# Dividing by the softmax row sums behind the product with Wv, with paired spreads of the reciprocals

**Profiler page.** How to read it: one execution, slowest core, us unless ns; L and a number is a source line. 1 busy time by engine, 2 the same in 40 slices (tenths; PEclk the granted TensorE clock), 3 DMA queues, 4 the chain that set the end, 5 groups by cost and what they waited for, 6 DMA issues and landing times.

```text
span 219.3 us, 5317 instructions
## 1 busy us (share of the span) xinstructions
PE 204.3 (93%) x2175; PEld 154.8 (71%) x2175; DVE 127.2 (58%) x237; ACT 145.7 (66%) x252; POOL 121.9 (56%) x96
## 2 busy tenths in 40 slices
PE   0799989999999999999999999999897899999994
PEld 0665547777877778787788779865776877777762
DVE  2588877556757475337696502530669766666502
ACT  2586889978979789756477776515656976665310
POOL 2048569999999999996816992341443011111110
PEclk9999999999999999999999999999999999999999
DMA  6899999999898798799439999964000049963001
GB/s 180 319 396 436 378 190 220 190 183 180 166 197 164 135 197 165 132 161 226 93 106 385 338 217 184 368 242 190 1 3 0 3 161 341 345 201 113 3 0 48
DMA packets 68208, 41.44 MB, mean 189 GB/s; under 512 B 54604, under 2 KB 64532, under 8 KB 67860
## 3 DMA queue, kind: packets, MB, share of 16 engines
q1 hardware_dynamic: 68184, 41.10, 74.0%
HBM read 27.21 MB, written 0.26 MB: 125 GB/s over the span
## 4 chain that ended last, share of the span: by engine, by line
PE 79%; DVE 6%; ACT 4%; issue 3%; POOL 3%; DMA 2%; SPq 2%; POOLq 0%; ACTq 0%
PE ps L601 18%; PE ps L565 16%; PE ps L739 13%; PE ps L712 6%; PE ps L506 5%; PE ps L651 5%; PE ps L666 4%; DMA region_x<-region_c 2%; SPq L342 2%; PE ps L619 2%; PE ps L630 2%; PE ps L586 1%; PE ps L659 1%; PE ps L750 1%; POOL region L423 1%
## 5 line engine op out<-in xcount | busy, mean ns | idle before, releaser
L1194 DVE TENSOR_REDUCE nmax<-ps 128x1 f32<-128x1024 f32 x32 | 39.1, 1223 | 25.8 <-PE ps L565 25.8
L565 PE MATMUL ps<-region_x,region_q 128*128 128x512 f16 x192 | 46.6, 379 | 1.5 <-ACT region_p L907 1.0
L601 PE MATMUL ps<-region_t,region_c 128*128 128x128 f16 x768 | 47.6, 219 | 0.0
L601 PEld LDWEIGHTS ps<-region_t,region_c 128*128 128x128 f16 x768 | 45.3, 98 | 3.0
L907 ACT ACTIVATE region_p<-ps,nbias 128x1024 f32<-128x1024 f32 x32 | 35.9, 1120 | 14.5 <-DVE nbias L1196 14.4
L423 POOL TENSOR_TENSOR region<-region_p,region 128x1024 f16<-128x1024 f32 x19 | 40.4, 2134 | 5.2 <-ACT region L892 4.7
L565 PEld LDWEIGHTS ps<-region_x,region_q 128*128 128x128 f16 x192 | 17.2, 98 | 19.1 <-issue 2.4
L1043 DVE TENSOR_TENSOR region_t<-ps,region_t 128x512 f16<-128x512 f32 x34 | 22.1, 686 | 7.3 <-ACT region_t L851 4.7
L496 POOL TENSOR_TENSOR region_t<-region_t 68x256 f16<-68x256 f32 x7 | 4.7, 671 | 38.5 <-ACT region_t L983 38.5
L892 ACT CAST region<-region_p 128x1024 f16<-128x1024 f32 x18 | 18.8, 1046 | 0.5
L851 ACT CAST region_t<-ps 128x512 f16<-128x512 f32 x26 | 13.9, 588 | 6.9 <-PE ps L506 6.8
(11 more groups left out here) (180 smaller groups left out, 368.8 us busy)
## 6 DMA issues: line engine op xcount, KB each, us to landing
region<-in_L_ffn_w_dram SPq DMA_DIRECT2D x4, 1024.0 KB, 7.8
region_k<-in_L_ffn_w_dram SPq DMA_DIRECT2D x4, 1024.0 KB, 9.3
region_q<-in_L_ffn_w_dram SPq DMA_DIRECT2D x4, 1024.0 KB, 11.1
region_c<-in_L_ffn_w_dram SPq DMA_DIRECT2D x4, 1024.0 KB, 7.7
ctx_in<-in_ctx_dram SPq DMA_DIRECT2D x4, 512.0 KB, 7.4
region_k<-in_L_attn_v_dram SPq DMA_DIRECT2D x1, 2048.0 KB, 15.8
region<-in_L_attn_k_dram SPq DMA_DIRECT2D x1, 2048.0 KB, 18.7
region_a<-in_L_xattn_Wq_dram SPq DMA_DIRECT2D x2, 512.0 KB, 5.6
```

What stands on the lines that cost most here:

```text
L565: mm = pe.matmul(score_ps(g)[:, half * BANK:(half + 1) * BANK], qt[:, qw, b, 2 * t:2 * t + 2, :], ctxT[:, b % 2, cw, half * BANK:(half + 1 ...
L601: mm = pe.matmul(bank(1, PV)[:, q * P:(q + 1) * P], ctx_sb[:, b, cw, c], pT[:, g % TURNED, pw, c, :], start=(c == 0 and cw + pw == 0), sto ...
L1194: dve.tensor_reduce(nmax[:, g:g + 1], score_ps(g), AX.X, ALU.max, negate=True).then_inc(nmax_ok, 1)
```

**Old kernel.**

| what | value |
|---|---|
| median of the timed runs | 222.56 us |
| the profiled execution, its own time | 221.07 us |
| its span in the profile | 219.3 us |
| TensorE matmul busy | 204.3 us (93%) |
| ScalarE busy | 145.7 us (66%) |
| VectorE busy | 127.2 us (58%) |
| GpSimd busy | 121.9 us (56%) |
| mean of one score product, 128 x 512 (L565), and their number | 379 ns, 192 |
| one copy of the spread reciprocals on ScalarE (L880), median | 578 ns |

**Computes.**

```python
qh = (layernorm(x) @ Wq)                      # 16 heads of 64
kh, vh = kv @ Wk, kv @ Wv                     # kv: 4 x 1024 x 128
attn = softmax(qh @ kh.T * 64 ** -0.5)        # per batch and head
out = (attn @ vh).reshape(B, N, 1024)
x = x + out @ Wo + bo
x = x + bank(layernorm(x))                    # gelu(normed scores) @ v
x = x + experts(layernorm(x))                 # top-17 tokens per expert and batch
```

**Modification.** The multiplication by the reciprocals moves from the attended context (all 16 heads, before Wv) to the result of Wv. There head h takes 64 partitions, so one partition needs the reciprocals of one head of each pair: the reciprocals are written 64 columns wide per tile, and one turn of a 128 x 128 block spreads two tiles. `scale_attended` on VectorE becomes a copy. The copies of the Wv result, three on ScalarE and one on VectorE, become four multiplications on VectorE (`scale_values`). The spread reciprocals now lie in two buffers that are kept per half. Spreads are made at other steps. Besides, TensorE turns the identity 20 times before the first normalised tokens and 8 times before the first gather; nothing reads these results.

```diff
-        rden = sb("rden", [P, TILES])
+        rden_wide = xn[:, 1, :].rearrange("p (q a) -> p q a", q=GT)
-        rb = wk_sb[:, 0:BANK]
+        rb = [r.rearrange("p (m b s) -> p m b s", m=4, b=2)
+              for r in (wk_sb[:, 0:BANK], xT[:, :, :].rearrange("p c t -> p (c t)"))]
...
+        spread_at = {6: 0, 10: 1, 14: 2, 18: 3, 26: 4, 28: 5, 30: 6}
+        recip_at = {5: 0, 9: 1, 13: 2, 17: 3, 21: 4, 27: 5, 29: 6, 33: 7}
...
+            def keep_clock(n, dst):
+                for _ in range(n):
+                    pe.transpose(dst[:, 0:P], ident[:, :], ident[:, :])
             pe.wait_ge(consts, 1)
+            keep_clock(20, bank(1, 1))
             pe.wait_ge(normed, NJ)
...
             def spread_recip(k):
...
-                for q in range(GT):
-                    g = GT * k + q
-                    mm = pe.transpose(bank(1, MISC)[:, q * P:(q + 1) * P], rden[:, g:g + 1].to_broadcast([P, P]), ident[:, :])
+                for n in range(2):
+                    mm = pe.transpose(bank(1, MISC)[:, n * P:(n + 1) * P],
+                                      rden_wide[:, 2 * n:2 * n + 2, :].rearrange("p r a -> p (r a)"), ident[:, :])
...
+                if g in spread_at:
+                    spread_recip(spread_at[g])
                 if g >= LAG:
-                    if (g - LAG) % GT == 0:
-                        spread_recip((g - LAG) // GT)
                     attend(g - LAG)
...
             router(1)
+            keep_clock(8, bank(0, 0))
             gather(0)
...
             def recip_copy(k):
-                if k:
-                    act.wait_ge(attended, k)
-                misc_copy(("r", k), rb)
+                b, half = divmod(k, 2)
+                act.wait_ge(misc_ps, k + 1)
+                act.copy(rb[half][:, :, b % 2, :], bank(1, MISC, 4 * SEQ).rearrange("p (m s) -> p m s", m=4)).then_inc(misc_act, 1)
...
-                if g in (23, 24):
-                    misc_copy(("v", g - 23), aT[:, 4 * (g - 23):4 * (g - 23) + 4, :])
...
             bank_turned(0, (0, 1))
-            act.wait_ge(vp_ps, 1)
-            act.copy(aT[:, 0:4, :], bank(1, 0)).then_inc(vp_out, 1)
             bank_turned(0, (2, 3))
...
-            def scale_attended(k):
+            def copy_attended(k):
                 dve.wait_ge(pv_ps, GT * (k + 1))
-                dve.wait_ge(misc_act, misc_no["r", k] + 1)
                 b, tq = divmod(k, 2)
-                dve.tensor_tensor(oT[:, 8 * tq:8 * tq + 8, b * SEQ:(b + 1) * SEQ],
-                                  bank(1, PV).rearrange("p (h s) -> p h s", s=SEQ),
-                                  rb[:, :].rearrange("p (h s) -> p h s", s=SEQ), ALU.mult).then_inc(attended, 1)
+                dve.tensor_copy(oT[:, 8 * tq:8 * tq + 8, b * SEQ:(b + 1) * SEQ],
+                                bank(1, PV).rearrange("p (h s) -> p h s", s=SEQ)).then_inc(attended, 1)
+            def scale_values(j, half):
+                dve.wait_ge(vp_ps if j else early_ps, half + 1)
+                dve.wait_ge(misc_act, 4 * j + 3 + half)
+                dve.tensor_tensor(aT[:, 4 * half:4 * half + 4, :],
+                                  (bank(1, half) if j else bank(1, MISC)).rearrange("p (m t) -> p m t", m=4),
+                                  rb[half].rearrange("p m b s -> p m (b s)"), ALU.mult).then_inc(vp_out if j else early_out, 1)
...
+                if g in (24, 25):
+                    scale_values(0, g - 24)
...
-                if g >= 5 and (g - 5) % GT == 0:
-                    k = (g - 5) // GT
+                if g in recip_at:
+                    k = recip_at[g]
                     dve.wait_ge(exped, GT * k + GT)
-                    dve.reciprocal(rden[:, GT * k:GT * k + GT], den[:, GT * k:GT * k + GT]).then_inc(recip, 1)
+                    if k:
+                        dve.wait_ge(misc_ps, k)
+                    dve.reciprocal(rden_wide, den[:, GT * k:GT * k + GT].rearrange("p (q a) -> p q a", a=1).to_broadcast([P, GT, HD])).then_inc(recip, 1)
...
-            scale_attended(GROUPS - 1)
-            bank_turned(0, (0, 1))
-            dve.wait_ge(vp_ps, 2)
-            dve.tensor_copy(aT[:, 4:8, :], bank(1, 1).rearrange("p (m t) -> p m t", m=4)).then_inc(vp_out, 1)
-            bank_turned(0, (2, 3))
+            copy_attended(GROUPS - 1)
+            bank_turned(0, (0,))
+            scale_values(1, 0)
+            scale_values(1, 1)
+            bank_turned(0, (1, 2, 3))
```

More of the change, by code:

```diff
@@ L215, in perceiver_kernel @@
         vp_ps = sem("vp_ps")
+        early_ps, early_out = sem("early_ps"), sem("early_out")
         vp_out = sem("vp_out")
@@ L278, in perceiver_kernel @@
         qk_banks = [bank(0, 2), bank(0, 3)] + 2 * [bank(1, TURN0), bank(1, TURN1)] + [bank(1, PV), bank(1, MISC)]
-        MISC_ORDER = [("r", 0), ("r", 1), ("r", 2), ("r", 3), ("r", 4), ("v", 0), ("v", 1), ("r", 5), ("r", 6), ("r", 7)]
-        misc_no = {key: n for n, key in enumerate(MISC_ORDER)}
+        spread_at = {6: 0, 10: 1, 14: 2, 18: 3, 26: 4, 28: 5, 30: 6}
+        recip_at = {5: 0, 9: 1, 13: 2, 17: 3, 21: 4, 27: 5, 29: 6, 33: 7}
         def per_expert(row):
@@ L574, in spread_recip @@
                 pe.wait_ge(recip, k + 1)
-                n = misc_no["r", k]
-                if n:
-                    pe.wait_ge(misc_act, n)
-                else:
-                    pe.wait_ge(small_ok, 1)
-                if k == 5:
+                if k == 0:
+                    pe.wait_ge(small_ok, 1)
+                else:
+                    pe.wait_ge(misc_act, k)
+                if k == 4:
                     pe.wait_ge(x1_ok, 1)
@@ L610, in values @@
                     dst = bank(1, MISC)
-                    pe.wait_ge(misc_act, misc_no["v", half])
+                    if half == 0:
+                        pe.wait_ge(misc_act, 4)
+                    else:
+                        pe.wait_ge(early_out, 1)
                 else:
@@ L620, in values @@
                                        oT[:, place(h), j * P:(j + 1) * P], start=True, stop=True)
-                mm.then_inc(misc_ps if j == 0 else vp_ps, 1)
+                mm.then_inc(early_ps if j == 0 else vp_ps, 1)
             def project(j):
@@ L624, in project @@
                 if j == 0:
-                    pe.wait_ge(misc_act, misc_no["v", 1] + 1)
+                    pe.wait_ge(early_out, 2)
                 else:
                     pe.wait_ge(vp_out, 2)
-                    pe.wait_ge(misc_act, len(MISC_ORDER))
+                    pe.wait_ge(misc_act, GROUPS)
                 for m in range(MC):
@@ L794, in _ @@
                 if g == 29:
-                    pe.wait_ge(misc_act, misc_no["r", 5] + 1)
+                    pe.wait_ge(misc_act, 6)
                     turn_x1(0)
@@ L877, in _ @@
             context_hi(0)
-            def misc_copy(key, dst):
-                act.wait_ge(misc_ps, misc_no[key] + 1)
-                act.copy(dst, bank(1, MISC)).then_inc(misc_act, 1)
             def x1_turned(j):
@@ L917, in _ @@
                     staged_hi(("p", g), probs[:, g % 3])
-                if g >= 6 and (g - 6) % GT == 0:
-                    recip_copy((g - 6) // GT)
+                if g in spread_at:
+                    recip_copy(spread_at[g])
                 if g in ctx_at:
@@ L1188, in _ @@
                 if g >= 10 and (g - 10) % GT == 0:
-                    scale_attended((g - 10) // GT)
+                    copy_attended((g - 10) // GT)
+                if g in (24, 25):
+                    scale_values(0, g - 24)
                 if g == 26:
@@ L1222, in _ @@
                     x1_lo(0)
-            scale_attended(GROUPS - 2) if (STEPS - 1 - 10) // GT < GROUPS - 2 else None
+            copy_attended(GROUPS - 2) if (STEPS - 1 - 10) // GT < GROUPS - 2 else None
             mean_square(0)
-            scale_attended(GROUPS - 1)
-            bank_turned(0, (0, 1))
-            dve.wait_ge(vp_ps, 2)
-            dve.tensor_copy(aT[:, 4:8, :], bank(1, 1).rearrange("p (m t) -> p m t", m=4)).then_inc(vp_out, 1)
-            bank_turned(0, (2, 3))
+            copy_attended(GROUPS - 1)
[3 more added lines that the diff above has]
+            bank_turned(0, (1, 2, 3))
             residual1(1)
```

**After the run.** New time over old: 1.0206, so slower.

The changed kernel takes 226.95 us, the median of four runs (226.75 to 227.56), against 222.4 us before (221.85 to 223.18): a ratio of 1.0206, 95% interval 1.0173 to 1.0238. It is slower by about 4.6 us, where a gain of 2 us was forecast. Its profiled execution has a span of 225.8 us, before 219.3 us. The profiles differ by more than the medians, as the profiled execution of the changed kernel is its longest (227.56 us) and that of the kernel before a short one (221.07 us, at a granted clock of 1.00, where 36 of 48 later executions of that kernel ran at 0.985 to 0.992).

A forecast was written before the change was run, and what follows sets the result against it. TensorE was taken to bound the kernel between the ramp and the expert stage. 222.56 - 1.7 (spreads) - 0.4 (identity turns at the start) + 0.1 (longer reciprocals) = 220.6 us, range 219.3 to 222.0 us.

The forecast's parts named there:

- The size of the reciprocal: On VectorE, each reciprocal grows from 4 to 256 columns: from 0.17 us to an estimated 0.4 us.
- Off the path except in the ramp: The longer VectorE reciprocals were claimed not to lengthen the path, except in the ramp, where 0.1 us was charged.
- The turns saved, 1.7 us: Spreading reciprocals on TensorE: two turns per group instead of four, eight groups saving 0.22 us each, 1.7 us in all.
- Scaling behind Wv as an even exchange: VectorE copies where it multiplied and takes three evictions from ScalarE; second-half projection starts within 0.1 us of before.
- The identity turns at the start, 0.4 us gained: In the ramp, twenty turns fill 4.4 us of TensorE's wait so it no longer starts at half rate: 0.4 us saved.
- The eight turns before the gather, nothing: Eight identity turns, 0.9 us at full rate, fit in the gather's 1.31 us wait and change nothing.
- The way named to a slower kernel: GpSimd becomes the limit, longer reciprocals and scalings delay maxima and exponentials: about 1 us added, 223.8 us; slower given 0.04.

**Why the prediction was wrong.**

The main cause of the measured outcome: the reciprocals of the row sums, taken over 256 columns instead of 4, take 1.75 us each instead of 0.17 us, and they stand on VectorE directly ahead of the copy that empties TensorE's bank of the attended context. Put alone into the kernel before, they made it take 226.64 us against 222.33 us, about as much as the whole change (226.95 us against 222.4 us); 3.5 us of it lie in the stage of scores and attended products. In the same stage the changed kernel loses 4.3 us (89.82 us instead of 85.51 us), and its chain of waits holds the reciprocal for 5.6 us.

- **The size of the reciprocal.** The prediction took 0.4 us for a reciprocal of 256 columns, from normalisations of 256 columns at 0.37 us each; it measured 1.75 us. That is the step that failed first: a reciprocal is not priced by another operation of the same width. From 4 to 256 columns it grows by 1.59 us, 6.3 ns per column. The Trainium skill, "VectorE: DVE Perf Modes", section "First, the fixed hardware budget", says that the reciprocal is made by an iterated divide in VectorE's pipe, with a repeat count of 8. The trace agrees in kind: 1.75 us for 256 columns, where a copy of 256 columns took 0.29 us.
- **"Off the path except in the ramp."** The prediction charged the longer reciprocals 0.1 us in all, and this failed too. VectorE was only 63% busy in that stage (53.8 of 85.5 us), but the path is not set by its share: before, VectorE had emptied the bank of the attended context 0.8 us before TensorE went on into it, and the longer reciprocal put 1.58 us ahead of that. With the reciprocals kept 256 wide and four of them moved behind the copy (and three spreads moved with them), the changed kernel took 223.23 us instead of 226.95 us, with VectorE as busy as ever (140.9 us against 140.7 us).
- **The turns saved, 1.7 us.** The price of one spread was right: two turns take 0.22 us of the chain, four took 0.44 us. The count was not: the chain of the kernel before holds seven spreads, as the first lies ahead of the scores of tile 8 and off the chain, so the term is 7 x 0.22 = 1.5 us (and the eight counted make 1.8 us, not 1.7 us). With narrow reciprocals behind the copy and no identity turns at the start, the changed kernel took 220.97 us against 222.66 us before, 1.7 us less. That this equals the forecast term is in part luck: the profiles of these two kernels, both at a granted clock of 1.00, have spans of 218.5 us and 219.3 us, and the stage that has six of the spreads is 0.8 us shorter instead of 1.3 us. Where the rest goes is not shown, and the turns per group were not changed alone. In the kernel as changed, the saving was spent in the waits.
- **Scaling behind Wv as an even exchange.** Nothing speaks against it, though it was not isolated: that fastest kernel has all four multiplications on VectorE, and in the changed kernel the projection of the second half starts 14.39 us behind the first bank scores, before 14.61 us, which is the 0.22 us of the last spread.
- **The identity turns at the start, 0.4 us gained.** Right at the place in three of the four kernels that have them, and wrong in the end. In the changed kernel itself the second part of Wq landed late, at 11.34 us, and the first scores began 0.46 us later than before. Alone in the kernel before, the twenty turns brought the first scores forward by 0.43 us, and the kernel took 223.44 us against 222.66 us. What the step left out is what the earlier ramp meets: the turned context of the second batch, needed at tile 8, landed 1.6 us later than before. The Trainium skill, "TensorE: Matmul & The Clock Gate", section "What's actually happening", has TensorE at 1.2 GHz when idle and at 2.4 GHz when busy; the first four turns of data, 1.09 us without and 0.66 us with the twenty ahead of them, agree, though the profile's column of the granted clock reads 1.00 in the first 10 us of the kernels before and after. In the changed kernel itself these four still took 1.00 us.
- **The eight turns before the gather, nothing.** As forecast in the trace: they took 1.07 us of a wait (forecast 0.9 us), and the gather started 0.39 us behind them, when VectorE's operand was there. They were not tried alone.
- **The way named to a slower kernel**, GpSimd becoming the limit, is not what happened: in the stretch from 45 to 60 us its busy time fell from 14.84 to 13.57 us. The longer reciprocals were named beside it as delaying the maxima, at 1 us in all. They were the cause, at four times that. (The 223.8 us given for this way do not follow from its 1 us: 222.56 + 1 is 223.6.)

The late landing at tile 8 is shown as an effect of the turns by the two pairs of kernels that differ only in them, and by all eight profiles: with the turns (four kernels) the transfer took 5.7 to 6.3 us and TensorE waited 1.9 to 2.2 us; without (four) it waited 0.4 us or less, and where the chain of waits holds the transfer (three of them) it took 4.6 to 4.7 us. Why the transfer is late stays open. One candidate: a load of 16 KB of instructions falls there, and near it the transfers almost stand still for a microsecond. The kernel after, and the fastest kernel without turns, in 40 slices of the stretch from 33 to 43 us (what the transfers moved, GB/s):

```profile
GB/s 213 196 147 227 244 217 209 219 221 215 218 179 161 250 249 207 213 214 216 209 285 147 15 0 6 9 9 161 508 360 262 492 295 302 289 292 290 290 289 293
```

```profile
GB/s 219 222 211 221 223 210 203 154 211 257 213 218 218 215 215 222 204 228 287 164 246 377 393 393 279 16 71 205 266 37 5 0 3 9 9 72 291 289 290 292
```

In the first, the silence (slices 23 to 27, 0 to 15 GB/s) comes at 38.5 to 39.8 us, before the turned context has landed at 40.7 us. In the second it comes at 40.5 to 41.8 us, after TensorE has already taken up the turned context at 38.23 us. The twenty turns put 40 matmuls and weight loads more ahead of TensorE's program, and the load of instructions came 2 to 4 us earlier in all four kernels that have them. That the load causes the silence was not isolated. And in the kernel before with the turns alone the silence cannot be the cause: its transfer ran from 33.56 to 39.90 us, the longest of all, and the only slices under 25 GB/s lie behind it, at 40.25 to 40.75 us. A second candidate, not tested: with the turns, the next transposing DMA was issued 1.7 to 2.1 us before the turned context had landed, without them 0.7 us before or later.

**What to carry to other kernels.**

Price an operation by its own kind, a reciprocal by reciprocals. Where few values are needed wide, take the reciprocal narrow and copy it wide, in a place where the copy may have to wait for GpSimd. Before an operation on a half-idle engine is made longer, look at what stands right behind it in that engine's order and by how much that is early; here 0.8 us was the whole allowance, at an engine with 5 us idle in 15. In the kernel here the faster place was one step later, behind the copy. Filling a wait at the start can be right for the engine and still cost time: with the twenty turns alone the first scores came 0.43 us earlier and the kernel took 0.8 us more.

**What the runs showed of the hardware.**

- A reciprocal on VectorE costs 6.3 ns per column of 32-bit data, (1753 - 167) ns over 252 columns, while a copy of 256 columns in on-chip memory took 0.29 us when GpSimd was idle.
- That copy took from 294 to 2217 ns in the fastest kernel. In the seven of its eight cases in which GpSimd was at work, it ended about 0.15 us after the GpSimd operation that was running when it began. The timeline of that kernel:

```profile
71.50 4.26 POOL L426 TENSOR_TENSOR region<-region_p,region 128x1024 f16<-128x1024 f32 x2
71.56 2.22 DVE L1221 COPY xn<-rden 128x256 f32<-128x256 f32 x1
```

  The first of these two GpSimd operations runs from 71.50 to 73.6 us, as its like of 2.13 us do, and the copy, begun 0.06 us after it, ends at 73.78 us. The Trainium skill, "SBUF — State Buffer", section "SBUF: two separate sides", says that VectorE and GpSimd share a pair of ports, held for a whole instruction by the one that comes first. The copy agrees with that in these seven cases; with narrow reciprocals ahead of the copy of the attended context, one copy of 0.29 us at 70.03 us ran through in the middle of a GpSimd operation with a scalar (69.05 to 71.82 us). The wide reciprocal, at 1742 to 1754 ns in the three kernels that have it, shows no such wait.
- In the changed kernel with the reciprocals moved behind the copy, TensorE waited 2.0 us for the context at tile 8 and its granted clock was then 0.53 from 40 to 42 us and 0.62 from 42 to 44 us, near the lower of its two levels; the six score products of tile 8 took 2.58 us on the chain instead of 1.47 us. In the kernel after, with a wait of 1.9 us at the same place, the granted clock stayed at 1.00, and the six products took 1.47 us in the two other kernels with that wait as well. So a wait that looks like 2 us can cost 3.
